# Output stage of a two-layer block on one core: a quarter of each strip's diagonal blocks made by ScalarE

## The chip, the cores and the metric

One Trainium2 chip, one of its cores, one launch. The metric is the device time of the whole kernel in microseconds. Time of the kernel before: median 7993.13 us of 3 runs (7982.27 to 8010.47).

## The reference

The reference takes 8 images of 128 channels by 64x64 pixels through two layers, each a convolution with normalisation and then a mixture of experts over the 32768 pixels as tokens. Layer 0 has an involution with a 7x7 window and 8 routed experts with a capacity; layer 1 a 3x3 convolution, and then four small experts whose gates come from a graph attention over 524288 edges (a softmax of the scores over the edges of each node, a layer norm, the best two of four experts, a softmax of these two). Only the end matters here:

```python
scores = _layernorm(agg, ln_gamma, ln_beta).reshape(M, HEADS, NUM_EXPERTS).mean(1)
topk_s, topk_i = jax.lax.top_k(scores, TOP_K)
w = jax.nn.softmax(topk_s, axis=-1)
for ei in range(NUM_EXPERTS):
    g = jnp.where(topk_i == ei, w, 0.0).sum(-1)
    hh = jax.nn.gelu(x @ W1[ei] + b1[ei], approximate=False)
    out = out + g[..., None] * (hh @ W2[ei] + b2[ei])
```

The result is `x + out`, token by token, stored with channels first.

## The kernel before

The kernel is one program of stages after one another: involution and routing, experts of layer 0, convolution and sort of the edges, edge states with the experts of layer 1, a join of partitions, and last `gates_and_output`, the stage of the change, which fills the time from about 7551 us to the end.

In this stage an image n (B = 8) has 4096 tokens, cut into 8 strips (LT = 8) of 512 tokens (NT); strip c of image n is step r = 8n + c, 64 steps in all. A strip has K1 = 4 groups of 128 tokens, and there are NE = 4 experts. The output of the experts, `ys`, lies in memory strip by strip, with the 128 tokens of a group on the partitions, then expert, group and channel. Weighting each token's column with its gate and adding the four experts is done on TensorE: for each group and expert a 128x128 block of `ye` is multiplied with a 128x128 diagonal matrix that holds the gates of the 128 tokens, and 16 such products are added up in PSUM (`share`, lines 2216 and 2221; line 2216 adds the experts' bias times gates, from `gt`). A float32 product stands in the trace as two matmul records, so a strip has 32 of line 2221 and 2 of line 2216.

Who does what:

- GpSimd (line 2193) gathers for each token the sums of its edges, `st`, by 256 indirect DMAs, 32 an image, and waits for nobody between them. `got[n]` tells that image n's are there.
- VectorE computes the gates (`node_gates`, lines 2274 to 2321), some 47 small chained operations an image. Three times an image it asks ScalarE for an answer (`asks`, `exped`): two exponentials (lines 2236, 2237), a square root (line 2239) and an exponential (line 2241). It also makes the 16 diagonals of a strip in one operation (`spread`, line 2327: the unit matrix, in PSUM, times the gates, 128x2048) and adds finished output to the image (`out`, line 2337, two strips behind).
- TensorE turns the image's gates (line 2205) and runs `share` for each strip.
- ScalarE gives the three answers and then copies the turned gates out of PSUM, four copies (line 2248).
- SP's queue loads `ye` (a ring of 6 strips, line 2174), loads images and stores them.

VectorE's order is written by hand: for each step r it runs `spread(r)`, then six operations of the gates of the next image, then `out(r - 2)`. The step of the gates that needs the gathered rows, line 2279, falls into strip 0; the three asks fall into strips 1, 3 and 6; the gates are complete in strip 7. The diagonals have three buffers (DEEP = 3): `spread(r)` waits until strip r - 3 is done on TensorE. PSUM has four banks for the strips. In image 7 there are no gates to compute for a next image. ScalarE's order is by images: the three answers for image n, then its copies.

Of the kernel before, what the change touches and what calls it, by code (L numbers as in the profile page):

```python
# [10 lines left out]
ACT = mybir.ActivationFunctionType  # L11
# [5 lines left out]
P = 128  # L17
B, H, W = 8, 64, 64
# [4 lines left out]
LT = HW // NT  # L23
# [921 lines left out]
NH, NE = 4, 4  # L945
# [698 lines left out]
K1 = NT // P  # L1644


def node_tables(nodes):

    flat = nodes[:].rearrange("p z c -> p (z c)")
    cut = NTL * ROW  # L1650
    return (flat[:, 0:cut].rearrange("p (t c) -> p t c", c=ROW),
            flat[:, cut:cut + NTL * NH].rearrange("p (t c) -> p t c", c=NH))
# [467 lines left out]
def gates_and_output(nc, x3, ys, y, res, nodes, ends, ident, w):  # L2120


    last_i, _, has = ends
    RING, DEEP, BANKS, LAG = 6, 3, 4, 2
    T = TILES
    with ExitStack() as ctx:
        sb = lambda n, s, d=F32: ctx.enter_context(nc.sbuf_tensor(f"f_{n}", s, d))
        sem = lambda n: ctx.enter_context(nc.semaphore(f"f_{n}"))
        acc = [ctx.enter_context(nc.psum_tensor(f"f_acc{i}", [P, NT], F32)) for i in range(BANKS)]
        bank = [ctx.enter_context(nc.psum_tensor(f"f_bank{i}", [P, NT], F32)) for i in range(2)]  # L2130
        unit = ctx.enter_context(nc.psum_tensor("f_unit", [P, NT], F32))
        xo = sb("xo", [P, 2, HW])
        ye = sb("ye", [P, RING, NE, NT])
        diag = sb("diag", [P, DEEP, K1 * NE, P])
        gt = sb("gt", [P, 2, K1, P])
        b2 = sb("b2", [P, P])
        mine = sb("mine", [P, T])
        strips, ranks = sb("strips", [P, LT]), sb("ranks", [P, K1])
        bias = sb("bias", [P, LT, P])
        g = sb("g", [P, B * T, NE])  # L2140
        st = sb("st", [P, B * T, RES])
        tr, td = node_tables(nodes)
        par = sb("par", [P, 3, HF])
        e4 = sb("e4", [P, NE])
        es, mh, mn, d0, d1, den = (sb(n, [P, T, NH]) for n in ("es", "mh", "mn", "d0", "d1", "den"))
        agg, tmp = sb("agg", [P, T, HF]), sb("tmp", [P, T, HF])
        hb, mean, var, m1, m2, i1 = (sb(n, [P, T]) for n in ("hb", "mean", "var", "m1", "m2", "i1"))
        made, consts, chain, asks, exped = (sem(n) for n in ("made", "consts", "chain", "asks", "exped"))
        got = [sem(f"got{n}") for n in range(B)]
        x_loaded = [sem(f"image_loaded{s}") for s in range(2)]  # L2150
        y_loaded = [sem(f"experts_loaded{s}") for s in range(RING)]
        gates_ready, gates_psum, gates_turned = sem("gates_ready"), sem("gates_psum"), sem("gates_turned")
        diag_ready, out_psum, out_ready = sem("diag_ready"), sem("out_psum"), sem("out_ready")
        stored = [sem(f"stored{s}") for s in range(2)]
        STEPS = B * LT
        block = ctx.enter_context(nc.Block())

        @block.sync
        def _(sp):
            def load(n):  # L2160
                sp.dma_start(xo[:, n % 2], x3[n]).then_inc(x_loaded[n % 2], 16)

            def store(n):
                sp.wait_ge(out_ready, LT * (n + 1))
                sp.dma_start(y[n], xo[:, n % 2]).then_inc(stored[n % 2], 16)

            sp.dma_start(b2[:], w["b2"]).then_inc(consts, 16)
            for k, n in enumerate(("b_gat", "ln_gamma", "ln_beta")):
                sp.dma_start(par[:, k], w[n].broadcast_to([P, HF])).then_inc(consts, 16)
            for r in range(STEPS):  # L2170
                n, t = divmod(r, LT)
                if r >= RING:
                    sp.wait_ge(out_psum, r - RING + 1)
                sp.dma_start(ye[:, r % RING], ys[r]).then_inc(y_loaded[r % RING], 16)
                if r in (1, 3):
                    load(r // 2)
                if t == 0 and n >= 2:
                    store(n - 2)
                if t == 3 and n >= 2:
                    sp.wait_ge(stored[n % 2], 16 * (n // 2))  # L2180
                    load(n)
            store(B - 2)
            store(B - 1)
            for s in range(2):
                sp.wait_ge(stored[s], 16 * (B // 2))
# [13 lines left out]
        @block.tensor  # L2199
        def _(pe):  # L2200
            def gates(n):
                pe.wait_ge(gates_ready, n + 1)
                if n >= 2:
                    pe.wait_ge(gates_turned, n - 1)
                nc.tensor.transpose(bank[n % 2][:, 0:P], g[:, n * T:(n + 1) * T].rearrange("p t e -> p (t e)"),
                                    ident[:]).then_inc(gates_psum, 1)

            def share(r):
                n, c = divmod(r, LT)
                pe.wait_ge(diag_ready, r + 1)  # L2210
                pe.wait_ge(y_loaded[r % RING], 16 * (r // RING + 1))
                if r >= BANKS:
                    pe.wait_ge(out_ready, r - BANKS + 1)
                if c == 0:
                    pe.wait_ge(gates_turned, n + 1)
                nc.tensor.matmul(acc[r % BANKS][:], bias[:, c], gt[:, n % 2].rearrange("p k j -> p (k j)"),  # L2216
                                 start=True, stop=False)
                for k in range(K1):
                    t = slice(k * P, (k + 1) * P)
                    for e in range(NE):  # L2220
                        mm = nc.tensor.matmul(acc[r % BANKS][:, t], ye[:, r % RING, e, t],  # L2221
                                              diag[:, r % DEEP, NE * k + e], start=False,
                                              stop=(k == K1 - 1 and e == NE - 1))
                mm.then_inc(out_psum, 1)

            pe.wait_ge(made, 5)
            for r in range(STEPS):
                if r % LT == 0:
                    gates(r // LT)
                share(r)  # L2230

        @block.scalar
        def _(act):
            for n in range(B):
                act.wait_ge(asks, 3 * n + 1)
                nc.scalar.activation(d0[:], d0[:], ACT.Exp)
                nc.scalar.activation(d1[:], d1[:], ACT.Exp).then_inc(exped, 1)
                act.wait_ge(asks, 3 * n + 2)
                nc.scalar.activation(var[:], var[:], ACT.Sqrt).then_inc(exped, 1)
                act.wait_ge(asks, 3 * n + 3)  # L2240
                nc.scalar.activation(m2[:], m2[:], ACT.Exp).then_inc(exped, 1)
                act.wait_ge(gates_psum, n + 1)
                if n == 0:
                    act.wait_ge(made, 4)
                if n >= 2:
                    act.wait_ge(out_psum, LT * (n - 1))
                for k in range(K1):
                    last = nc.scalar.activation(gt[:, n % 2, k], bank[n % 2][:, 0:P], ACT.Copy, scale=ranks[:, k:k + 1])
                last.then_inc(gates_turned, 1)

        @block.vector
        def _(dve):
            tt, ts = nc.vector.tensor_tensor, nc.vector.tensor_scalar
# [69 lines left out]
            def spread(r):  # L2323
                if r >= DEEP:
                    dve.wait_ge(out_psum, r - DEEP + 1)
                wide = [P, K1 * NE, P]
                tt(diag[:, r % DEEP], unit[:, 0:P].unsqueeze(1).broadcast_to(wide),  # L2327
                   g[:, K1 * r:K1 * (r + 1)].rearrange("p t e -> p (t e)").unsqueeze(2).broadcast_to(wide),
                   ALU.mult).then_inc(diag_ready, 1)

            def out(r):
# [18 lines left out]
            for r in range(STEPS):  # L2350
                n, t = divmod(r, LT)
                if t == 0:
                    for _ in turn:
                        pass
                    dve.wait_ge(gates_ready, n + 1)
                    turn = node_gates(n + 1) if n + 1 < B else iter(())
                spread(r)
                for _ in range(SHARE):
                    next(turn, None)
                if r >= LAG:  # L2360
                    out(r - LAG)
# [4 lines left out]
def metaformer(nc, x, y, w):  # L2366
# [12 lines left out]
    with ExitStack() as ctx:  # L2379
# [34 lines left out]
        edge_states(nc, passed, rows, srcs, cont, v, res, hn, ys, ident, w["conv"]["att_src"], w["gelu"], nodes, adst)  # L2414
        join_partitions(nc, res, dsts, endtab, ident)
        gates_and_output(nc, x3, ys, y, res, nodes, (last_i, first_i, has), ident, w["gates"])


# [35 lines left out]
```

## Time and profile before

| | |
|---|---|
| median of 3 runs | 7993.13 us |
| the profiled execution | 7991.42 us, its span 7989.7 us |
| output stage: first gather, first diagonals, last matmul starts | 7551.5, 7614.8, 7981.9 us |
| TensorE, VectorE, GpSimd, ScalarE busy over the whole span | 89%, 67%, 63%, 27% |
| VectorE's line 2327 | 64 times, 2283 ns each |

All times in the rows are microseconds from the span's start, of the one profiled execution. PE is TensorE's matmuls, PEld its weight loads, DVE VectorE, ACT ScalarE, POOL GpSimd, SPq the queue of SP. A name such as f_diag is the buffer `diag` of this stage. Matmul ends are modelled, so starts are the better guide on TensorE.

### The profile page before, as it was taken

Reading aid. Unit: us, or ns where it says so; the run is one execution under the profiler, and the core shown is the slowest. Engines: PE = TensorE matmul, PEld = TensorE weight load, DVE = VectorE, ACT = ScalarE, POOL = GpSimd, SP = SyncE. Lnnn points to the kernel's source line nnn. Section 1 sums busy time; section 2 is a strip of 40 time slices with the busy share of each in tenths; the row PEclk is TensorE's granted clock in tenths of the full one; section 3 lists DMA queues with packets and bytes.
Section 4 is the critical chain, followed back from the end, with each engine's and each line's share of the span. In section 5 each row is a group of like instructions: output and inputs, shape, how many; then the busy total and the mean of one; then the engine's idle time right before and its main releaser. Section 6 shows DMA issues by size and latency. Waiting matters only on the chain. (4 is left out here: it accounts for less than half of the span.)

```text
span 7989.7 us, 97304 instructions
## 1 busy us (share of the span) xinstructions
PE 7120.7 (89%) x34853; PEld 5221.1 (65%) x34853; DVE 5327.8 (67%) x7812; ACT 2136.4 (27%) x4196; POOL 5064.7 (63%) x4822
## 2 busy tenths in 40 slices
PE   8899895999599999399999999999999999999568
PEld 5677674666334444277777777777777777777467
DVE  6777664777755441277777777777767777777588
ACT  5666654444221221011111111111111111111110
POOL 2444344777546362677777777777777777777573
PEclk9999997999799999699999999999999999999889
DMA  6112111222213442811111111211111111111257
GB/s 180 59 58 88 57 55 59 86 59 59 92 58 92 78 70 45 70 45 42 42 42 43 41 43 44 50 42 42 42 42 42 42 42 42 42 42 43 82 198 270
DMA packets 467804, 533.45 MB, mean 67 GB/s; under 512 B 243904, under 2 KB 386686, under 8 KB 445826
## 3 DMA queue, kind: packets, MB, share of 16 engines
q1 hardware_dynamic: 298658, 327.93, 15.1%
q0 software_dynamic: 149632, 72.60, 7.1%
q10 hardware_dynamic: 19296, 130.03, 4.1%
q8 instruction: 134, 2.20, 0.1%
q14 instruction: 84, 0.69, 0.0%
HBM read 263.12 MB, written 278.84 MB: 68 GB/s over the span
## 5 line engine op out<-in xcount | busy, mean ns | idle before, releaser
L1882 POOL DMA_INDIRECT e_row<-rows_dram,e_idx x3328 | 3165.0, 951 | 1022.9 <-issue 1014.5
L1777 PE MATMUL e_found<-e_pieces,e_hot 128*128 128x512 f32 x12288 | 3043.4, 400 | 0.0
L1777 PEld LDWEIGHTS e_found<-e_pieces,e_hot 128*128 128x128 f32 x12288 | 2245.2, 188 | 498.5
L1914 DVE TENSOR_TENSOR e_hot<-e_spread,e_lows 128x1024 fp32r<-128x1024 f32 x770 | 935.3, 1215 | 300.8 <-PE e_spread L1763 294.3
L1939 DVE TENSOR_TENSOR e_prod<-e_found,e_pick 128x512 f32<-128x512 f32 x768 | 530.1, 690 | 799.3 <-PE e_found L1777 793.9
L1847 ACT ACTIVATE e_ex<-e_dx 128x512 f32<-128x512 f32 x64 | 38.5, 601 | 2929.7 <-DVEq L1975 2929.7
L1944 DVE TENSOR_REDUCE e_row<-e_prod 128x16 f32<-128x512 f32 x768 | 785.3, 1023 | 0.0
L811 POOL DMA_INDIRECT yb_dram<-b_y,b_home x320 | 547.2, 1710 | 207.4 <-issue 103.6
L1790 PE MATMUL e_bank<-e_h,e_w 128*128 128x512 f32 x1024 | 521.1, 634 | 173.0 <-ACT e_hid L1837 173.0
L312 POOL COPY a_xr<-a_xp 128x1573 f32<-128x1573 f32 x104 | 223.3, 2153 | 546.2 <-DVE a_xp L605 406.8
L1799 PEld LDWEIGHTS e_bank<-e_w,e_hid 128*128 128x128 f32 x4096 | 497.7, 195 | 100.9 <-issue 100.9
L1318 PE MATMUL c_conv<-c_xp,c_w 128*128 128x512 f32 x1152 | 519.8, 606 | 0.0
L1799 PE MATMUL e_bank<-e_w,e_hid 128*128 128x128 f32 x4096 | 495.5, 277 | 0.0
L1166 POOL DMA_INDIRECT v_dram<-c_ad,keep_first_i x256 | 257.7, 1007 | 354.2 <-ACT c_ad L1391 159.4
L319 POOL DMA_INDIRECT xb_dram<-a_xs,a_sidx x256 | 319.0, 1246 | 232.1 <-DVE a_sidx L662 161.1
L1790 PEld LDWEIGHTS e_bank<-e_h,e_w 128*128 128x128 f32 x1024 | 188.4, 200 | 365.4 <-ACT e_hid L1837 248.7
L444 PE MATMUL a_bank<-a_taps,a_shared 128*128 128x100 f32 x2704 | 382.5, 279 | 27.9 <-ACT a_so L509 17.8
L1763 PEld LDWEIGHTS e_spread<-keep_ident,e_code 128*128 128x128 f32 x1540 | 285.8, 189 | 182.1 <-DMA e_att<-in_conv_att_src 106.9
L1488 DVE TENSOR_TENSOR c_xs<-c_xs,c_rl 128x512 f32<-128x512 f32 x64 | 44.4, 694 | 537.0 <-ACT c_rl L1348 536.7
L1763 PE MATMUL e_spread<-keep_ident,e_code 128*128 128x128 f32 x1540 | 296.7, 274 | 117.3 <-DMA e_att<-in_conv_att_src 106.8
L1318 PEld LDWEIGHTS c_conv<-c_xp,c_w 128*128 128x128 f32 x1152 | 216.8, 192 | 281.9 <-issue 281.0
L1176 POOL DMA_INDIRECT keys<-dsts_dram,keep_last_i x256 | 261.4, 1021 | 213.3 <-DVE c_frst L1460 97.5
(393 smaller groups left out, 10118.4 us busy)
## 6 DMA issues: line engine op xcount, KB each, us to landing
ys_dram<-e_y ACTq DMA_DIRECT2D x64, 1024.0 KB, 3.9
f_ye<-ys_dram SPq DMA_DIRECT2D x64, 1024.0 KB, 5.6
e_row<-rows_dram,e_idx POOLq DMA_INDIRECT x3328
res_dram<-e_st ACTq DMA_DIRECT2D x64, 768.0 KB
xb_dram<-a_blanks SPq DMA_DIRECT2D x8, 2580.0 KB, 31.7
b_tok<-xb_dram SPq DMA_DIRECT2D x80, 258.0 KB, 2.7
a_xr<-in_x SPq DMA_DIRECT2D x8, 2048.0 KB, 9.7
a_xs<-in_x SPq DMA_DIRECT2D x8, 2048.0 KB, 8.4
```

The source lines that it names most:

```text
L319: nc.gpsimd.indirect_dma_start(xb, bass.IndirectOffsetOnAxis(ap=sidx[:, t:t + 1], axis=0), ht[:, t], None, bounds_check=SLOTS - 1, oob_is_ ...
L444: mm = nc.tensor.matmul(bank[6 + v % 2][:, (b - b0) * G * NOUT:(b - b0 + 1) * G * NOUT], xt[:, u % 3, z % 4, :], taps[:, z, :], start=True ...
L811: nc.gpsimd.indirect_dma_start(yb, bass.IndirectOffsetOnAxis(ap=home[:, n % 4, k:k + 1], axis=0), y[:, n % 2, k], None, bounds_check=M - 1 ...
L1318: mm = nc.tensor.matmul(convb[n % 2][:], w9[:, k], xp[:, i % 2, 8 * s + a:8 * s + a + 8, b:b + W], start=(k == 0), stop=(k == K3 * K3 - 1))
L1763: nc.tensor.matmul(spread[:], code[:, s, j:j + 1].broadcast_to([P, P]), ident[:], start=True, stop=True).then_inc(code_spread, 1)
L1777: mm = nc.tensor.matmul(found[k % 2][:].rearrange("p s c -> p (s c)"), hot[:, k % 2, g], pieces[:, q, g].rearrange("p s c -> p (s c)"), st ...
L1790: nc.tensor.matmul(bank[m % UPB][:], w1[:, e, f * P:(f + 1) * P], h[:, s], start=True, stop=True).then_inc(up_psum, 1)
L1799: mm = nc.tensor.matmul(bank[UPB + n % DNB][:, t], hid[:, n % 2, f, t], w2[:, n % NE, f], start=(f == 0), stop=(f == NF1 - 1))
L1882: nc.gpsimd.indirect_dma_start(row[:, s, u], None, rows, bass.IndirectOffsetOnAxis(ap=idx[:, s, u:u + 1], axis=0)).then_inc(gath[s], 16)
L1914: nc.vector.tensor_tensor(hot[:, k % 2], spread[:].unsqueeze(1).broadcast_to([P, HG, P]), lows[:].unsqueeze(2).broadcast_to([P, HG, P]), A ...
L1939: nc.vector.tensor_tensor(prod[:, k % 2], found[k % 2][:], pick[:, j].unsqueeze(2).broadcast_to([P, HS, HF]), ALU.mult).then_inc(masked, 1)
L1944: nc.vector.tensor_reduce(row[:, s, UP + j, 0:HF], prod[:, k % 2].rearrange("p s c -> p c s"), AX.X, ALU.add).then_inc(picked, 1)
```

## The change

VectorE's `spread` makes only the first 12 (OWN) of a strip's 16 diagonals, those of token groups 0 to 2. ScalarE makes the other four by four copies of the unit matrix `ident`, each scaled by a column of the gates. A new semaphore, `diag_act`, tells TensorE that they are there, and `share` waits for it too. ScalarE's order is now by strips: for each step it makes its diagonals (with the same wait on strip r - 3), at strip 0 it waits for the image's gates first and copies the turned gates after its diagonals, and the three answers for image n + 1 come after the diagonals of strips 1, 3 and 6. The answers for image 0 come first.

```diff
+    OWN = (K1 - 1) * NE
@@
             def share(r):
                 n, c = divmod(r, LT)
                 pe.wait_ge(diag_ready, r + 1)
+                pe.wait_ge(diag_act, r + 1)
@@ block.scalar
-            for n in range(B):
+            def first_exps(n):
                 act.wait_ge(asks, 3 * n + 1)
                 ...
+            def root(n):
                 act.wait_ge(asks, 3 * n + 2)
                 ...
+            def last_exp(n):
                 act.wait_ge(asks, 3 * n + 3)
                 ...
+            def turned(n):
                 act.wait_ge(gates_psum, n + 1)
                 ...
+            def spread(r):
+                if r >= DEEP:
+                    act.wait_ge(out_psum, r - DEEP + 1)
+                for e in range(NE):
+                    last = nc.scalar.activation(diag[:, r % DEEP, OWN + e], ident[:], ACT.Copy,
+                                                scale=g[:, K1 * r + K1 - 1, e:e + 1])
+                last.then_inc(diag_act, 1)
+
+            act.wait_ge(made, 2)
+            ASKED = {1: first_exps, 3: root, 6: last_exp}
+            act.wait_ge(made, 2)
+            for step in (first_exps, root, last_exp):
+                step(0)
+            for r in range(STEPS):
+                n, c = divmod(r, LT)
+                if c == 0:
+                    act.wait_ge(gates_ready, n + 1)
+                spread(r)
+                if c == 0:
+                    turned(n)
+                if n + 1 < B and c in ASKED:
+                    ASKED[c](n + 1)
@@ block.vector
-                wide = [P, K1 * NE, P]
-                tt(diag[:, r % DEEP], unit[:, 0:P].unsqueeze(1).broadcast_to(wide),
-                   g[:, K1 * r:K1 * (r + 1)].rearrange("p t e -> p (t e)").unsqueeze(2).broadcast_to(wide),
+                wide = [P, OWN, P]
+                tt(diag[:, r % DEEP, 0:OWN], unit[:, 0:P].unsqueeze(1).broadcast_to(wide),
+                   g[:, K1 * r:K1 * (r + 1)].rearrange("p t e -> p (t e)")[:, 0:OWN].unsqueeze(2).broadcast_to(wide),
                    ALU.mult).then_inc(diag_ready, 1)
```

## Rows read from the trace of the kernel before

**Rows 1.** The page's part 4: the chain that ended last, by line.
```profile
DVE f_diag L2327 1%; POOL f_st L2193 1%; DVE f_xo L2337 0%; PE f_acc L2221 0%; PE f_acc L2216 0%; DVE f_es L2307 0%; DVE f_den L2288 0%; DMA f_st<-res_dram,keep_last_i 0%; DVE f_agg L2305 0%; DVE f_agg L2293 0%; DVE f_agg L2291 0%; DVE f_agg L2304 0%; DVE f_tmp L2298 0%; DVE f_agg L2297 0%; DVE f_agg L2292 0%
```

**Rows 2.** Chain of waits, 7896 to 7950: start, duration, work; first TensorE piece.
```profile
7946.53 1.10 PE f_acc L2216 x2
```

**Rows 3.** Busy by engine (PE, PEld, DVE, ACT, POOL), clock, DMA share, GB/s.
```profile
7722.50:7767.00 44.50, 38.17 (x274) 33.03 (x274) 41.87 (x63) 4.68 (x10) 33.94 (x35) 0.96 0.81 292
```

**Rows 4.** VectorE in order of time: start, duration, line; brackets: idle before, releaser.
```profile
7678.39 0.29 DVE L2279 TENSOR_TENSOR f_mh<-f_st,keep_has 128x128 f32<-128x128 f32 x1 [0.54 <-DMA f_st<-res_dram,keep_last_i]
...
7722.74 0.29 DVE L2279 TENSOR_TENSOR f_mh<-f_st,keep_has 128x128 f32<-128x128 f32 x1
...
7896.38 0.29 DVE L2321 TENSOR_TENSOR f_g<-f_d 128x128 f32<-128x128 f32 x1
...
7900.24 0.29 DVE L2279 TENSOR_TENSOR f_mh<-f_st,keep_has 128x128 f32<-128x128 f32 x1
```

**Rows 5.** GpSimd in order of time: the last gathers of images 2 and 7.
```profile
7673.48 1.01 POOL L2193 DMA_INDIRECT f_st<-res_dram,keep_last_i  x1 [0.30 <-issue]
...
7879.40 1.05 POOL L2193 DMA_INDIRECT f_st<-res_dram,keep_last_i  x1 [0.30 <-issue]
```

**Rows 6.** The gathered rows' buffer: landing of all 256 gathers.
```profile
DMA to landing us min/median/max: 2.2/4.3/8.4
```

**Rows 7.** Groups by line: busy us, mean ns; the first two of 7700 to 7990.
```profile
L2327 DVE TENSOR_TENSOR f_diag<-f_unit,f_g 128x2048 f32<-128x2048 f32 x52 | 118.7, 2283 | 0.0
...
L2305 DVE TENSOR_TENSOR f_agg<-f_agg,f_par 128x512 f32<-128x512 f32 x6 | 4.2, 693 | 0.2
...
L1914 DVE TENSOR_TENSOR e_hot<-e_spread,e_lows 128x1024 fp32r<-128x1024 f32 x770 | 935.3, 1215 | 300.8 <-PE e_spread L1763 294.3
L1939 DVE TENSOR_TENSOR e_prod<-e_found,e_pick 128x512 f32<-128x512 f32 x768 | 530.1, 690 | 799.3 <-PE e_found L1777 793.9
...
L1837 ACT ACTIVATE e_hid<-e_bank,e_b 128x512 f32<-128x512 f32 x512 | 345.0, 687 | 136.5 <-PE e_bank L1790 135.7
```

**Rows 8.** ScalarE in order of time, image 6.
```profile
7901.09 1.15 ACT L2248 ACTIVATE f_gt<-f_bank,f_ranks 128x128 f32<-128x128 f32 x4 [9.01 <-PE f_bank L2205]
7904.67 0.31 ACT L2236 ACTIVATE f_d<-f_d 128x128 f32<-128x128 f32 x1 [2.43 <-DVE f_d L2283]
...
7905.19 1.28 ACT L2239 ACT_TABLE_LOAD   x1
7919.65 0.23 ACT L2239 ACTIVATE f_var<-f_var 128x32 f32<-128x32 f32 x1 [13.17 <-DVE f_var L2300]
...
7936.00 0.23 ACT L2241 ACTIVATE f_m<-f_m 128x32 f32<-128x32 f32 x1 [14.82 <-DVE f_m L2314]
```

**Rows 9.** ScalarE in the involution: a square root (487), then a copy (551).
```profile
339.10 0.68 ACT L487 ACTIVATE a_sq<-a_bank,a_eps 8x512 f32<-8x512 f32 x1
339.86 0.49 ACT L551 ACTIVATE a_shared<-a_bank 128x384 f32<-128x384 f32 x1
```

**Rows 10.** TensorE in order of time: first matmuls of strips 0, 1, 3 to 6.
```profile
7902.38 1.10 PE L2216 MATMUL f_acc<-f_gt,f_bias 128*128 128x512 f32 x2 [1.33 <-ACT f_gt L2248]
...
7906.89 1.02 PE L2216 MATMUL f_acc<-f_gt,f_bias 128*128 128x512 f32 x2
...
7917.20 1.13 PE L2216 MATMUL f_acc<-f_gt,f_bias 128*128 128x512 f32 x2 [1.28 <-DVE f_diag L2327]
...
7923.24 1.12 PE L2216 MATMUL f_acc<-f_gt,f_bias 128*128 128x512 f32 x2 [1.35 <-DVE f_diag L2327]
...
7929.89 1.62 PE L2216 MATMUL f_acc<-f_gt,f_bias 128*128 128x512 f32 x2 [1.95 <-DVE f_diag L2327]
...
7936.07 1.02 PE L2216 MATMUL f_acc<-f_gt,f_bias 128*128 128x512 f32 x2
```

**Rows 11.** Stretches as in rows 3, within strip 5 and behind it.
```profile
7930.50:7933.90 3.40, 3.40 (x15) 2.88 (x14) 3.26 (x6) 0.00 (x0) 0.00 (x0) 0.51 0.55 202
7934.00:7938.00 4.00, 4.00 (x33) 3.52 (x32) 3.53 (x9) 0.23 (x1) 0.00 (x0) 1.00 0.23 39
```

More of the change, by code:

```diff
@@ L2152, in gates_and_output @@
         gates_ready, gates_psum, gates_turned = sem("gates_ready"), sem("gates_psum"), sem("gates_turned")
+        diag_act = sem("diag_act")
         diag_ready, out_psum, out_ready = sem("diag_ready"), sem("out_psum"), sem("out_ready")
```

## The prediction

> **What bounds the kernel now.** Read first the page's chain by line: line 2327, with which VectorE builds the diagonal blocks of the output stage, heads it [rows 1]. Then the chain of waits in order of time over image 6: it goes along VectorE from strip to strip (block, gate steps, addition of an output strip), and only at 7946.53 does it change to TensorE, which then carries the eight strips of image 7 [rows 2]. The stage's table by stretches shows the same: from 7722.5 to 7767 VectorE is busy 41.87 of 44.50 us, TensorE 38.17, GpSimd 33.94, ScalarE 4.68 [rows 3]. So VectorE sets the pace of images 1 to 6, TensorE that of image 7.
>
> Now ask who stands close behind VectorE. In each image VectorE takes up the gathered rows of the next one at line 2279. In image 1 it waited 0.54 us for them (7678.39); in images 2 and 6 (7722.74, 7900.24) it did not [rows 4], nor in those between. That is a pace of (7900.24 - 7722.74)/4 = 44.4 us an image. GpSimd issues these gathers, 32 an image, without waiting for anybody: the last of image 2's starts at 7673.48, the last of image 7's, 160 gathers later, at 7879.40 [rows 5], so (7879.40 - 7673.48)/5 = 41.2 us an image. The first of these let VectorE go at 7678.39, 4.9 us after its start; landings of all gathers lie between 2.2 and 8.4 us, median 4.3 [rows 6]. GpSimd is thus only 3.2 us an image faster than VectorE. This is the number that decides here.
>
> **The change part by part.** VectorE's block shrinks from 16 diagonals (2048 elements) to 12 (1536). Line 2327 takes 2283 ns for 2048; the nearest other sizes are 1215 ns for 1024 and 690 ns for 512 [rows 7]. By the first pair the quarter is worth (2283 - 1215)/2 = 534 ns, by the second (2283 - 690)/3 = 531 ns, and in plain proportion 571 ns. I take 0.534, for it is read between sizes of the same engine and type; 0.53 to 0.57 are the ends. Per image that is 8 x 0.534 = 4.27 us, and VectorE alone would then run at 44.4 - 4.3 = 40.1 us.
>
> ScalarE gets four copies a strip of 128x128 with a scale read from memory. The same form, at line 2248, takes 1.15 us for four in a row, reading PSUM; an activation of this size from SBUF lasts 0.31, so four without any overlap 1.24 [rows 8]. I take 1.15, beginning when VectorE's own 1.75 us begin or earlier (the wait, that strip r-3 is done, is the same). It ends first and costs TensorE nothing. ScalarE's busy time goes from 4.7 to some 13 us an image, of 41.
>
> The order by strips is what could spoil this, so each place is weighed. Strip 1's ask (first two exponentials): ScalarE must by then have done the gates' copies of line 2248 and the diagonals of strips 8n and 8n+1. Today it waits 2.43 us for that ask [rows 8]. It gets one set of copies more after the gates (1.15), and VectorE comes 3 x 0.53 = 1.6 us sooner relative to TensorE on the way from strip 5, plus 0.53 in strip 1 itself; against that stand the wait for the gathers (1.1 us, below) and the clock (1.67, below). 2.43 - 1.15 - 2.13 + 1.1 = 0.3 us are left without the clock, 1.9 with it. The asks of strips 3 and 6 are met after a wait of 13.17 and 14.82 us today; in front of each there now stand one strip's copies and a table load, 1.28 us [rows 8], together 2.43, begun with VectorE's block of 1.75 or before, and VectorE has gate steps to do behind the block before it asks. No further table loads: after a square root with its table, copies follow with no load between [rows 9]. At an image's head the diagonals of strip 8n come before the gates' copies; the gates are ready over 4 us before their transpose reaches ScalarE (7896.67 against 7901.09) [rows 4, 8], so ScalarE is through by then. Queued behind ScalarE's new waits are only these answers, and VectorE waits for them. TensorE gets one more wait a strip, already met; nearest rows: a strip entered on a wait has first matmuls of 1.10 us, one entered without of 1.02 [rows 10]. I take 0 since the wait is met, at most 0.1 a strip, of which 8 count.
>
> What is late next. VectorE freed runs into the gathers. Image 0 is bound by them anyway, so nothing is won before 7678.39. From there the arrival of image 7's gathers counts: 7879.40 + 4.9 = 7884.3 in place of 7900.24, a gain of **15.9 us** (VectorE alone would give 40 blocks x 0.534 = 21.4 and be there at 7878.9 if none had made it wait; at 40.1 us against 41.2 it comes 1.1 us early each time). With landings of 2.2 or 8.4 us the term is 18.6 or 12.4. SP's loads go out sooner as TensorE runs faster; the DMA engines are busy 0.81 now [rows 3] and would be 0.81 x 44.5/41.2 = 0.87, which is why I keep the upper landing in the range. After that point VectorE has strips 1 to 5 of image 6 before it hands over: 5 x 0.534 = **2.7 us**.
>
> From strip 5 on TensorE has no slack: started at 7929.89 by VectorE, it runs strips 5, 6, 7, the gates and then image 7 [rows 10]. What VectorE wins in strips 6 and 7 is lost, as its diagonals merely lie ready. But strip 5 itself lasts 6.18 us (7929.89 to 7936.07) where the strip after the gates, 7902.38 to 7906.89, lasts 4.51: its first part ran with a granted clock of 0.51, the lower level of 1.2 GHz, and it was back at 1.00 by 7934 [rows 10, 11]. What TensorE did before: it stood idle 1.28, 1.35 and then 1.95 us; after the first two its first matmuls lasted 1.13 and 1.12, after the third 1.62 us, so after the first two the clock stayed [rows 10]. The third gap becomes 1.95 - 0.53 = 1.42 us, nearer to 1.35 than to 1.95, so I take it that the clock stays up: **1.67 us** more. [...]
>
> **The sum:** 15.9 + 2.7 + 1.7 = 20.3 us off the profiled execution's 7991.42 (span 7989.7), so 7971.1. The median of the three runs is 1.71 higher at 7993.13; 7993.13 - 20.3 = **7972.8**.
>
> **Rivals.**
> (a) The clock still falls at strip 5: 18.6 us, 7974.5. For it: the gap stays the longest of the three.
> (b) The gathers don't bind, since their landing shortens or GpSimd speeds up when VectorE is less busy: 45 blocks x 0.534 = 24.0, + 1.67 = 25.7 us, 7967.4. Against it: 7879.40 is a time that no wait on VectorE sets.
> (c) ScalarE answers late at strip 1 or the crowded DMA engines land the gathers at 8.4 us: 12.4 + 2.7, with or without the clock, less up to 1 us: 14 to 17 us, some 7978. It decides if strip 1's slack of 0.3 us is used up and the gathers' wait behind it doesn't hide it.
> (d) Slower: VectorE and ScalarE don't truly run side by side when both write the diagonals. The place is the block of each strip; the price 1.15 us of copies in series against 0.53 saved, +0.62 on 45 strips, +28 us, 8021. It decides from the point at which over 0.53/1.15 = 46% of the copies' time stops VectorE. Against it: in the experts' loop an operation of 512 elements takes VectorE 690 ns with 512 activations of 687 ns on ScalarE in the same stretch, and an operation of 512 elements here, beside an idle ScalarE, takes 693 [rows 7]. The Trainium skill, "ScalarE: Activation LUTs", section "Rules for kernel authors", gives products to VectorE as the faster engine; the rows agree on the price (1.15 against 0.53) and the rule would decide only if the two stood in series.
> (e) The block doesn't get shorter, or its time is hidden: 0 us, 7993.
>
> **How the numbers follow.** Forecast 0.53, (a) 0.20, (b) 0.08, (c) 0.10, (d) 0.04, (e) 0.05. The likeliest gives 7972.8. The three runs of the kernel before lie from 7982.27 to 8010.47, so a median of a few runs can be some 10 us off; 7972.8 with landing bounds (2.6 down, 3.6 up) and that scatter gives 7960 to 7986, and (c) and part of (e) widen it to 7992. About 0.3%, 24 us, is what a measurement of this kernel can tell from no change. The forecast of 20 us lies just inside: with a scatter of 10 us a third of it, and of (a) and most of (b), would read as faster by more. Faster 0.30, same 0.65, slower 0.05.
>
> **What would show it.** Line 2327 at 1.75 us; four copies of 1.0 to 1.15 us a strip on ScalarE, ended before VectorE's; line 2279 waiting about 1 us for gathers in images 1 to 6, at steps of 41.2; 7884 for the last; no clock below 1.00 in strip 5; TensorE beginning image 7 at 7926 (7946.53 - 20.3). Wrong if line 2279 never waits in images 2 to 6 (then b), if line 2285 or the gates' copies wait longer than 1 us (then c), or if other VectorE operations lengthen (then d).

## The result, and the profile after

| | before | after |
|---|---|---|
| median of 10 runs | 7994.51 us (7982.27 to 8010.47) | 7980.97 us (7967.63 to 7995.39) |
| ratio, 95% interval | 1 | 0.9979 (0.9971 to 0.9988) |
| profiled execution's span | 7989.7 us | 7976.0 us |
| first gather of the stage to start of the last strip | 7551.47 to 7977.62: 426.2 us | 7553.48 to 7963.89: 410.4 us |

The kernel is 0.21% faster, some 17 us by the ratio (10 to 23 by its interval) and 13.5 by the two medians; 20.3 were forecast. The last row of the table is the sharper ruler: this stage starts at another time in every execution, whatever the kernel, and its own length hardly varies (410.4 and 410.5 us in two profiled executions of the kernel after). By it the change is worth 15.7 us.

The chain of waits of the kernel after, from 7700 to 7900, summed by line of the program, and its last wait for gathered rows ("issue" is the time between two gathers in which GpSimd waits for nothing that the profile shows):

```profile
by line: POOL f_st L2195 70.1%; issue 21.7%; DMA f_st<-res_dram,keep_last_i 3.9%; DVE f_diag L2359 1.7%; DVE f_xo L2369 0.7%; DVE f_den L2320 0.5%; DVE f_agg L2321 0.3%; ACT f_d L2239 0.2%; DVE f_mn L2313 0.2%; DVE f_mh L2311 0.2%; DVE f_d 
...
7882.96 7.76 DMA f_st<-res_dram,keep_last_i
```

The path has changed its engine. Before, it ran along VectorE's blocks in these images; now it is GpSimd, gather after gather, up to the last gather's start at 7882.96 and the landing of its rows. The page's part 4 says it in its first line, where line 2327 stood [rows 1]:

```profile
POOL f_st L2195 3%; PE f_acc L2224 0%; PE f_acc L2219 0%; DVE f_diag L2359 0%; DMA f_st<-res_dram,keep_last_i 0%; DVE f_xo L2369 0%; ACT f_gt L2257 0%; DVE f_es L2339 0%; DVE f_den L2320 0%; DVE f_agg L2325 0%; DVE f_agg L2329 0%; DVE f_tmp L2322 0%; DVE f_tmp L2330 0%; DVE f_agg L2324 0%; DVE f_agg L2323 0%
```

VectorE in order of time, the line that takes up the gathered rows (2279 before, 2311 now), images 1 to 6, answering to [rows 4]; and the last gathers of images 2 and 7, answering to [rows 5]:

```profile
7681.54 0.29 DVE L2311 TENSOR_TENSOR f_mh<-f_st,keep_has 128x128 f32<-128x128 f32 x1 [5.72 <-DMA f_st<-res_dram,keep_last_i]
7724.07 0.29 DVE L2311 TENSOR_TENSOR f_mh<-f_st,keep_has 128x128 f32<-128x128 f32 x1 [2.49 <-DMA f_st<-res_dram,keep_last_i]
7766.02 0.29 DVE L2311 TENSOR_TENSOR f_mh<-f_st,keep_has 128x128 f32<-128x128 f32 x1 [1.84 <-DMA f_st<-res_dram,keep_last_i]
7806.88 0.29 DVE L2311 TENSOR_TENSOR f_mh<-f_st,keep_has 128x128 f32<-128x128 f32 x1 [0.74 <-DMA f_st<-res_dram,keep_last_i]
7848.78 0.29 DVE L2311 TENSOR_TENSOR f_mh<-f_st,keep_has 128x128 f32<-128x128 f32 x1 [1.87 <-DMA f_st<-res_dram,keep_last_i]
7890.81 0.29 DVE L2311 TENSOR_TENSOR f_mh<-f_st,keep_has 128x128 f32<-128x128 f32 x1 [2.02 <-DMA f_st<-res_dram,keep_last_i]
```

```profile
7676.12 0.95 POOL L2195 DMA_INDIRECT f_st<-res_dram,keep_last_i  x1 [0.30 <-issue]
...
7882.96 0.95 POOL L2195 DMA_INDIRECT f_st<-res_dram,keep_last_i  x1 [0.30 <-issue]
```

In this execution VectorE waits in every image where it waited in none of images 2 to 6 before. (In the second profiled execution of the kernel after it waited 5.75, 2.53, 2.28, 0, 0.55 and 3.18 us in images 1 to 6.) And the distance from the last gather's start to line 2311 has grown: 5.4 us in image 1 (7681.54 - 7676.12), 7.85 in image 6.

The groups of the stage from 7700 on: name, shape, count, busy time, mean ns of one:

```profile
L2359 DVE TENSOR_TENSOR f_diag<-f_unit,f_g 128x1536 f32<-128x1536 f32 x52 | 91.0, 1750 | 0.0
L2264 ACT ACTIVATE f_diag<-keep_ident,f_g 128x128 f32<-128x128 f32 x207 | 64.0, 390 | 33.3 <-DVE f_g L2353 17.7 <-PE f_acc L2224 15.5
```

VectorE's block takes 1.75 us where it took 2.28 [rows 7]. Four copies take 1.26 to 1.28 us on ScalarE. Its order, image 5 to 6, answering to [rows 8]:

```profile
7881.50 0.23 ACT L2248 ACTIVATE f_m<-f_m 128x32 f32<-128x32 f32 x1 [9.75 <-DVE f_m L2346]
7881.64 1.26 ACT L2264 ACTIVATE f_diag<-keep_ident,f_g 128x128 f32<-128x128 f32 x4
7885.83 1.28 ACT L2264 ACTIVATE f_diag<-keep_ident,f_g 128x128 f32<-128x128 f32 x4 [2.94 <-DVE f_g L2353]
7889.62 1.14 ACT L2257 ACTIVATE f_gt<-f_bank,f_ranks 128x128 f32<-128x128 f32 x4 [2.51 <-PE f_bank L2207]
7890.64 1.28 ACT L2264 ACTIVATE f_diag<-keep_ident,f_g 128x128 f32<-128x128 f32 x4
7894.71 0.31 ACT L2239 ACTIVATE f_d<-f_d 128x128 f32<-128x128 f32 x1 [2.79 <-DVE f_d L2315]
```

ScalarE is never what is late: it has 2.79 us to spare at strip 1's ask, 9.75 at strip 6's, 2.51 before the gates' transpose reaches it. TensorE waits 1.32 us for the turned gates at the head of an image, as before (1.33). TensorE in strips 3 to 6 of image 6, answering to [rows 10]:

```profile
7906.18 1.13 PE L2219 MATMUL f_acc<-f_gt,f_bias 128*128 128x512 f32 x2 [1.74 <-DVE f_diag L2359]
7911.69 1.12 PE L2219 MATMUL f_acc<-f_gt,f_bias 128*128 128x512 f32 x2 [0.82 <-DVE f_diag L2359]
7917.80 1.13 PE L2219 MATMUL f_acc<-f_gt,f_bias 128*128 128x512 f32 x2 [1.41 <-DVE f_diag L2359]
7922.34 1.02 PE L2219 MATMUL f_acc<-f_gt,f_bias 128*128 128x512 f32 x2
```

Strip 5 lasts 4.54 us (7917.80 to 7922.34) where it lasted 6.18. The stretches show why: granted clock 1.00 (the third number from the end of a row), the upper level of 2.4 GHz, where it was 0.51, near the lower of 1.2 GHz [rows 11]. The first row lies within strip 5, the others show image 5's and image 6's whole pace:

```profile
7917.80:7921.00 3.20, 3.20 (x23) 2.72 (x24) 2.99 (x8) 0.00 (x0) 0.00 (x0) 1.00 0.75 300
...
7848.80:7890.80 42.00, 36.59 (x273) 31.99 (x273) 37.39 (x63) 14.10 (x43) 26.92 (x27) 1.00 0.85 311
7890.80:7932.80 42.00, 36.60 (x274) 32.02 (x274) 39.45 (x64) 14.23 (x43) 0.00 (x0) 1.00 0.80 304
```

VectorE idles more (it is busy 37.39 of 42.00 us in image 5, against 41.87 of 44.50 [rows 3]); the DMA engines' share went from 0.81 to 0.85 and 0.80 in images 5 and 6, ScalarE's busy time from 4.68 to 14.10 us an image.

### The profile page after: what moved, and what is told of

It is laid out like the page before. It is cut to its first block and busy times, and to the rows that moved or that the text cites. A ratio compares the mean times of both kernels' runs of the same rounds, so it can differ in the third digit from the quotient of the medians.

```text
span 7976.0 us, 97622 instructions
## 1 busy us (share of the span) xinstructions
PE 7108.2 (89%) x34853; PEld 5210.9 (65%) x34853; DVE 5300.0 (66%) x7812; ACT 2210.8 (28%) x4452; POOL 5067.1 (64%) x4822
## 5 line engine op out<-in xcount | busy, mean ns | idle before, releaser
L1914 DVE TENSOR_TENSOR e_hot<-e_spread,e_lows 128x1024 fp32r<-128x1024 f32 x770 | 935.9, 1215 | 301.5 <-PE e_spread L1763 288.4
L312 POOL COPY a_xr<-a_xp 128x1573 f32<-128x1573 f32 x104 | 224.5, 2164 | 543.0 <-DVE a_xp L605 406.4
```

The lines of the kernel that those rows point to most:

```text
L1914: nc.vector.tensor_tensor(hot[:, k % 2], spread[:].unsqueeze(1).broadcast_to([P, HG, P]), lows[:].unsqueeze(2).broadcast_to([P, HG, P]), A ...
```

## The experiments

In the table, "stage" is the time from the first gather's start to the last strip's start on TensorE, in the profiled execution; "to rows" ends at the start of line 2311 (or what answers to it) in image 6, "tail" is the rest. The ratio is to the kernel before, by all runs.

| kernel | stage | to rows | tail | ratio (95% interval) |
|---|---|---|---|---|
| before | 426.2 | 348.8 | 77.4 | 1 |
| after | 410.4 | 337.3 | 73.1 | 0.9979 (0.9971 to 0.9988) |
| after, once more | 410.5 | 337.5 | 73.1 | 0.9970 (0.9958 to 0.9982) |
| fewer gathers, before | 405.6 | 328.2 | 77.4 | 0.9967 (0.9955 to 0.9980) |
| fewer gathers, after | 375.9 | 302.8 | 73.1 | 0.9929 (0.9918 to 0.9941) |
| copies to a spare buffer | 426.2 | 348.8 | 77.4 | 0.9996 (0.9987 to 1.0005) |
| eight copies | 406.5 | 336.1 | 70.4 | 0.9965 (0.9951 to 0.9979) |
| two copies | 414.0 | 339.5 | 74.6 | 0.9986 (0.9977 to 0.9995) |
| no image loads | 406.9 | 333.8 | 73.1 | 0.9979 (0.9969 to 0.9990) |
| image loads in halves | 406.4 | 333.4 | 73.1 | 0.9970 (0.9958 to 0.9982) |
| wait one strip later | 406.8 | 335.4 | 71.4 | 0.9979 (0.9970 to 0.9988) |
| all three together | 404.1 | 335.1 | 69.0 | 0.9962 (0.9949 to 0.9975) |
| all three, once more | 403.4 | 334.4 | 69.0 | 0.9972 (0.9962 to 0.9981) |

**Is it the gathers that cap the change?** The cause was taken away in both kernels: a quarter of the gathers is left out, and the rows that are not fetched are zero, so both kernels return other gates for those tokens.

```diff
-                for t in range(n * T, (n + 1) * T):
+                for t in [t for t in range(n * T, (n + 1) * T) if t % 4 != 3]:
@@ VectorE's wait for got[n] (GpSimd's own at the end likewise)
-                dve.wait_ge(got[n], 16 * T)
+                dve.wait_ge(got[n], 12 * T)
@@ ahead of node_gates(0)
+            link(nc.vector.memset(st[:].rearrange("p (q four) c -> p q four c", four=4)[:, :, 3], 0.0))
```

Expected of the kernel before with fewer gathers:

> The kernel before, with every fourth gather of the output stage left out (24 of 32 an image; the rows not fetched are set to zero once by VectorE at the stage's start, so the gates of those tokens are others). GpSimd's pace falls from 41.2 to some 31 us an image. Theory (before, VectorE is the bound and GpSimd stands 3.2 us an image behind it): only the first two images win, as VectorE's long waits at line 2279 shrink: image 1's rows come about 20 us sooner, and the 0.54 us wait goes: 20.5 us faster than before, 7974, and 44.4 us an image as before. Rival (GpSimd already paces the kernel before): 10 us an image faster, 60 to 80 us in all.

and of the kernel after:

> The kernel after with the same fourth of the gathers left out. Theory (GpSimd's gathers cap the kernel after): with the cap gone VectorE's whole saving shows. From image 0's strip 1 to image 6's strip 5 there are 53 blocks x 0.534 = 28.3 us, and 1.7 for the clock: 30 us faster than the run with few gathers of the kernel before, about 7944; VectorE does 40.1 us an image and never waits at line 2311 from image 1 on. Rival (something else caps it, ScalarE's order, or TensorE): the difference stays near the 14 to 17 us seen with all gathers, 7957 to 7960.

Measured: 7977.92 us (median of 6) and 7947.44 (6), a difference of 30.5; stages 405.6 and 375.9 us, a difference of 29.7. The kernel before won 20.6 us in its stage, all of it in the first two images. The kernel after wins 34.5. Its line 2311 from image 1 to 5:

```profile
7665.71 0.29 DVE L2311 TENSOR_TENSOR f_mh<-f_st,keep_has 128x128 f32<-128x128 f32 x1
7705.87 0.29 DVE L2311 TENSOR_TENSOR f_mh<-f_st,keep_has 128x128 f32<-128x128 f32 x1
7746.02 0.29 DVE L2311 TENSOR_TENSOR f_mh<-f_st,keep_has 128x128 f32<-128x128 f32 x1
7786.19 0.29 DVE L2311 TENSOR_TENSOR f_mh<-f_st,keep_has 128x128 f32<-128x128 f32 x1
7826.25 0.29 DVE L2311 TENSOR_TENSOR f_mh<-f_st,keep_has 128x128 f32<-128x128 f32 x1
```

No bracket, so no wait; (7826.25 - 7665.71)/4 = 40.1 us an image, the pace that VectorE was forecast to have alone. So the change is worth 30 us when the gathers don't stand behind VectorE, and with all of them about half of that is left. The rival that ScalarE's order or TensorE caps it is out.

**ScalarE's part alone.**

```diff
-    OWN = (K1 - 1) * NE
+    OWN = K1 * NE
@@
+        other = sb("other", [P, DEEP, NE, P])
@@ ScalarE's spread(r)
-                    last = nc.scalar.activation(diag[:, r % DEEP, OWN + e], ident[:], ACT.Copy,
+                    last = nc.scalar.activation(other[:, r % DEEP, e], ident[:], ACT.Copy,
```

> ScalarE's half of the change alone: order by strips, its four copies a strip and TensorE's second wait are there, but the copies go to a buffer that nobody reads, and VectorE still makes all 16 diagonals. Theory (ScalarE's work is beside all else): as before, 0 +- 3 us. Rival d (VectorE and ScalarE don't run side by side when both write): 1.26 us x 45 to 53 strips, 57 to 67 us slower. Rival c (ScalarE's answers or the gates' copies come late): 1 to 10 us slower, with longer waits at line 2317 or before the gates' copies.

Measured: 0.9996 (0.9987 to 1.0005), stage 426.2 us as before. VectorE's block beside ScalarE's copies, over 7700 to 7990 of this kernel:

```profile
L2360 DVE TENSOR_TENSOR f_diag<-f_unit,f_g 128x2048 f32<-128x2048 f32 x52 | 118.7, 2284 | 0.0
L2265 ACT ACTIVATE f_other<-keep_ident,f_g 128x128 f32<-128x128 f32 x204 | 63.6, 390 | 38.7 <-DVE f_g L2354 21.1 <-PE f_acc L2225 17.6
```

2284 ns against 2283 [rows 7]: the two engines run side by side. Copies, order by strips and the second wait of TensorE cost nothing that can be seen. Here the copies go to another buffer than VectorE's block; that writing the same one costs nothing either is seen in the kernel after, whose block takes 1750 ns where 1749 were worked out. Rivals c (its ScalarE half) and d are out.

**A larger and a smaller dose.** Eight of the diagonals, and two:

```diff
-    OWN = (K1 - 1) * NE
+    OWN = (K1 - 2) * NE
@@ ScalarE's spread(r)
-                for e in range(NE):
-                    last = nc.scalar.activation(diag[:, r % DEEP, OWN + e], ident[:], ACT.Copy,
-                                                scale=g[:, K1 * r + K1 - 1, e:e + 1])
+                for k in range(K1 - 2, K1):
+                    for e in range(NE):
+                        last = nc.scalar.activation(diag[:, r % DEEP, NE * k + e], ident[:], ACT.Copy,
+                                                    scale=g[:, K1 * r + k, e:e + 1])
```

> The change taken further: ScalarE makes eight of the sixteen diagonals (some 2.4 us a strip), VectorE eight (2283 - 2 x 534 = 1.22 us). Theory (gathers cap images 1 to 6): nothing more is won up to line 2311 of image 6; behind it strips 1 to 5 give 5 x 0.534 = 2.7 us, for which TensorE's idle time of 1.74 + 0.82 + 1.41 us there is enough: 2 to 3 us faster than the kernel after, and line 2311 waits some 4 us more an image (6 in place of 2). Rival (VectorE's blocks still set the pace): another 45 x 0.534 = 24 us faster than the kernel after. Rival (ScalarE becomes late): slower than the kernel after.

```diff
-    OWN = (K1 - 1) * NE
+    OWN = (K1 - 1) * NE + 2
@@ ScalarE's spread(r)
-                for e in range(NE):
-                    last = nc.scalar.activation(diag[:, r % DEEP, OWN + e], ident[:], ACT.Copy,
+                for e in range(2, NE):
+                    last = nc.scalar.activation(diag[:, r % DEEP, NE * (K1 - 1) + e], ident[:], ACT.Copy,
```

> Half the dose of the change: ScalarE makes two of the sixteen diagonals, VectorE fourteen (1792 elements, 2283 - 267 = 2.02 us). Theory (GpSimd's pace of 41.2 to 41.4 us an image is a floor): VectorE alone runs at 44.4 - 8 x 0.267 = 42.3 us an image, still above the floor, so line 2311 doesn't wait in images 2 to 6 and the whole of what is saved shows: 45 x 0.267 = 12.0 us from the stage's first gather to the last strip, against 15.7 for the kernel after, which saves twice as much work. Rival (no floor; what the kernel after lacked of 24 went elsewhere, in proportion): half of 15.7, 8 us. The clock: TensorE's longest gap, ahead of strip 5, becomes 1.95 - 0.27 = 1.68 us. If the length of this gap decides, strip 5 is either 6.2 long as before (fallen) or 4.5 (stayed, another 1.7 us); the kernel after had gaps of 1.92 and 2.43 us behind which the clock stayed, so I expect that it stays: 13.7 us.

Eight copies: stage 406.5, 3.9 us less than after, of which 2.7 are the tail (73.1 to 70.4) as expected and 1.3 lie before it, where the rows were taken up 6.6 us after the last gather's start in place of 7.85:

```profile
7879.01 0.29 DVE L2312 TENSOR_TENSOR f_mh<-f_st,keep_has 128x128 f32<-128x128 f32 x1 [5.94 <-DMA f_st<-res_dram,keep_last_i]
```

VectorE waits 5.94 us where it waited 2.02: what is saved on blocks is waited for here. Two copies: stage 414.0, 12.1 us less than before. Half the work moved gives 12.1, all of it 15.7, twice of it 19.7. Up to the start of line 2311 in image 6, which is what the gathers bound, the three doses give 9.3, 11.4 and 12.7 us: the floor shows in them. In images 3 to 6 of the two copies' kernel line 2311 doesn't wait:

```profile
7729.08 0.33 DVE L2311 TENSOR_TENSOR f_mh<-f_st,keep_has 128x128 f32<-128x128 f32 x1 [1.54 <-DMA f_st<-res_dram,keep_last_i]
7771.38 0.29 DVE L2311 TENSOR_TENSOR f_mh<-f_st,keep_has 128x128 f32<-128x128 f32 x1
7813.66 0.29 DVE L2311 TENSOR_TENSOR f_mh<-f_st,keep_has 128x128 f32<-128x128 f32 x1
7855.94 0.29 DVE L2311 TENSOR_TENSOR f_mh<-f_st,keep_has 128x128 f32<-128x128 f32 x1
7897.99 0.29 DVE L2311 TENSOR_TENSOR f_mh<-f_st,keep_has 128x128 f32<-128x128 f32 x1
```

(7897.99 - 7771.38)/3 = 42.2 us an image, 42.3 expected. I had expected no wait in image 2; it waited 1.54 us there, its rows being taken up 7.5 us after their last gather's start, and the sum came to 12.1 in place of 13.7. At strip 5 of images 3 to 6 the clock stayed up, behind gaps of 1.69 to 1.71 us.

**Why do the rows arrive later?** In the kernel after SP issues an image load of 2 MB just ahead of the last gather, 1.9 to 3.7 us in images 2 to 6; in the kernel before it came 0.3 to 13.1 us behind it:

```profile
7881.01 0.43 SPq L2163 DMA_DIRECT2D f_xo<-x_dram  x1
...
7882.96 0.95 POOL L2195 DMA_INDIRECT f_st<-res_dram,keep_last_i  x1 [0.30 <-issue]
```

While these rows of image 7 are on their way the DMA engines are full, which they are not in image 1, where 5.4 us were enough (the last two numbers of a row: DMA share, GB/s):

```profile
7676.10:7681.50 5.40, 4.08 (x31) 3.39 (x30) 0.00 (x0) 2.29 (x8) 4.16 (x5) 1.00 0.60 208
7883.00:7890.80 7.80, 6.58 (x54) 5.87 (x52) 5.59 (x11) 2.46 (x9) 0.91 (x1) 1.00 1.01 418
```

Two runs on this. First without the loads of images 2 to 7 (the images are then added to what lies in the buffer):

```diff
-                if t == 3 and n >= 2:
-                    sp.wait_ge(stored[n % 2], 16 * (n // 2))
-                    load(n)
@@ in out(r), strip 0
-                    dve.wait_ge(x_loaded[n % 2], 16 * (n // 2 + 1))
+                    dve.wait_ge(x_loaded[n % 2], 16)
+                    if n >= 2:
+                        dve.wait_ge(stored[n % 2], 16 * (n // 2))
```

> The kernel after with the six loads of images 2 to 7 (2 MB each) left out, so that these images are added to what lies in the buffer; the stores stay. In the kernel after, line 2311 of images 3 to 7 starts 6.7 to 7.9 us after the last gather's start, and SP issues an image load about 2 us before that gather (7881.01 against 7882.96). Theory (the gathers land late because they queue behind the image load, which VectorE's lockstep with GpSimd has moved onto them): 2.5 to 4.5 us in place of 6.7 to 7.9, so 3 to 5 us faster than the kernel after. Rival (it is the strips' loads of 1 MB, or the gathers' own queue): still 6.5 to 8 us, and the time of the kernel after.

Then with the loads in halves, later (each half has its semaphore, for which VectorE waits ahead of strips 0 and 4; the two loads of images 0 and 1 are halved too, at their old place):

```diff
@@ SP's queue
-            def load(n):
-                sp.dma_start(xo[:, n % 2], x3[n]).then_inc(x_loaded[n % 2], 16)
+            def load(n, h):
+                c = slice(h * (HW // 2), (h + 1) * (HW // 2))
+                sp.dma_start(xo[:, n % 2, c], x3[n][:, c]).then_inc(x_loaded[n % 2][h], 16)
@@
-                if t == 3 and n >= 2:
-                    sp.wait_ge(stored[n % 2], 16 * (n // 2))
-                    load(n)
+                if t in (4, 6) and n >= 2:
+                    if t == 4:
+                        sp.wait_ge(stored[n % 2], 16 * (n // 2))
+                    load(n, t // 2 - 2)
```

> The kernel after with each image load cut into two halves of 1 MB, issued one strip and three strips later than the whole load was. Nothing is left out. Theory (gathers queue behind the image load): the first half is then issued after the last gather of each image, line 2311 starts 2.5 to 5 us after the last gather's start, 2 to 4 us faster than the kernel after. Rival (the strips' loads do it): no change of the 6.7 to 7.9 us. Rival (the first half comes too late): line 2369 of strip 0 waits for it, and the time is that of the kernel after or slower.

From the last gather's start to line 2311, images 2 to 6: after 6.7, 7.4, 6.7, 7.3, 7.85 us; without the loads 5.4, 5.4, 5.7, 4.7, 4.8; in halves 5.5, 5.4, 5.4, 5.6, 4.6 (5.4, 5.4, 5.7, 4.8 and the first four of the halves with a wait; the other two without, so there the rows came earlier still). Stages 3.5 and 4.0 us shorter than after, with the same tail of 73.1. So the image load is what made the rows later, by 1.0 to 2.6 us in images 2 to 5 and by 3 in the last, the one that counts. The stage alone shows it: by the whole time the kernel without the loads (0.9979) can't be told from the kernel after. It isn't all of the landing: I had put 2.5 to 4.5 us without the load and 2.5 to 5 with the halves, and 4.7 to 5.7 and 4.6 to 5.6 remained. In the same traces the rows of images 0 and 1, during whose last gathers the DMA engines were busy 0.1 and 0.3 of the time, are there 2.3 to 2.5 us after their last gather's start. What holds the rest, the strips' loads of 1 MB being the nearest thing, was not tried.

**Where the tail begins.**

```diff
-            SHARE = 6
+            SHARE = (3, 7, 7, 7, 7, 7, 7, 7)
-                for _ in range(SHARE):
+                for _ in range(SHARE[t]):
```

> The kernel after with the gates' operations of the next image shared out as 3, 7, 7, 7, 7, 7, 7 over the strips, so that the wait for the gathers stands in strip 1 of an image, behind its block, and no longer in strip 0. Theory (the last gather's arrival starts the tail, and what VectorE does behind it is the path): one block and one addition less (1.75 + 0.69 us) stand between line 2311 of image 6 and the diagonals of strip 5, against one gate operation more (0.3): 2.1 us faster than the kernel after; GpSimd's pace of 41.2 to 41.4 us stays. Rival (TensorE is the path in the tail): no gain.

Tail 71.4 against 73.1: 1.7 us where 2.1 were expected. The stage won 3.6, since its rows also came 1.9 sooner, of which 1.0 is the landing (6.8 in place of 7.85) and 0.9 GpSimd's own time; that part wasn't foreseen. In this kernel the image loads go out 5.3 us and more ahead of the last gathers, and the rows are taken up 5.5 to 5.7 us behind them in images 2 to 5, 6.8 in image 6: less than with a load 2 to 4 us ahead.

**Together.** Half the diagonals on ScalarE, the loads in halves and the later wait:

> half_copies, image_halves and late_wait in one kernel. Theory: their gains over the kernel after add up until TensorE has no gap left in images 6 and 7. From line 2311 of image 6 on, TensorE has at least strips 2 to 7 of image 6 and all of image 7, 14 x 4.43 + 1.6 = 63.6 us, and the kernel after takes 7963.89 + 4.1 - 7890.81 = 77.2 us from there. Half the copies 2.7, halves 2 to 4, late wait 2.1, in sum 7 to 9 us faster than the kernel after, if ScalarE's 2.4 us a strip never stand in the way. Rival (some of them share one and the same gap): 4 to 5 us.

and once more, with the kernel after beside it on the same chip:

> The kernel after, unchanged, beside the two others on one chip. The stage from the first gather to the last strip's start takes 410 +- 2 us against 426 before; line 2311 starts 6.5 to 8 us after the last gather's start from image 3 on; 14 to 18 us faster than before.

> The kernel with half the diagonals on ScalarE, the image loads in halves and the wait for the gathers one strip later, unchanged, beside the kernel after on one chip. The stage takes 403 +- 2 us; 7 to 8 us faster than the kernel after. Rival (the difference of the earlier run was scatter): the same time as the kernel after.

The stage takes 404.1 and 403.4 us against 410.4 and 410.5, so 6.3 and 7.1 us less, where 7 to 9 and then 7 to 8 were expected; the tail is 69.0 both times, 4.1 less (2.7 and 1.7 were the single gains), and the rows come 2 to 3 us sooner. A likely reason for the missing part, which no run tested: in this kernel the first half of each image load stands 2.7 to 5.7 us ahead of the last gather again, where it stood 0.7 to 1.2 us behind it in the kernel with halves alone. In the whole time this can't be told: 7981.03 us (median of 10) against 7978.12 (6) for the kernel after beside it, 0.9972 and 0.9970 to the kernel before. It beats the kernel before; that it beats the kernel after is shown by the stage alone. The kernel after kept its stage (410.5) but not the rest of what was expected of it: it was 24 us faster than before by the ratio (14 to 34) in place of 14 to 18, and its rows were taken up 8.2, 7.2, 6.5 and 8.6 us after their last gather's start in images 3 to 6, in place of 6.5 to 8.

## Why the prediction was right, and where it was off

- **What bounds the kernel.** Right: GpSimd's gathers, whose pace is 3.2 us an image shorter than VectorE's, were named as the wall, and they are. With fewer gathers the gain is 30 us, with all of them 16.
- **VectorE's saving.** 0.534 us a block forecast, 2283 - 1750 = 533 ns measured (the row of 1215 ns writes another type, fp32r, than said, which did no harm: the row of 690 ns gave 0.531); VectorE's own pace 40.1 us forecast, 40.1 in the run with fewer gathers.
- **ScalarE's part.** 1.15 us taken, 1.24 as the upper bound; 1.26 to 1.28 measured, slightly over it: a copy with its scale read from memory takes 390 ns, not the 310 of the exponential beside which I put it. It made no difference. Strip 1's slack was put at 1.9 us with the clock up and is 2.79; no table load was added to the two an image. The spare-buffer run shows all this at 0 cost.
- **Arrival of image 7's rows: the term that was mis-sized.** I put 7884.3, 332.8 us after the first gather, a gain of 15.9; measured were 7890.81, 337.3 us after it, a gain of 11.4. Of the 4.5 us missing, 2.95 are the landing (7.85 in place of 4.9) and 1.55 GpSimd's own time between first and last gather (329.5 in place of 327.9). The 4.9 was read where VectorE had waited, in image 1, at a moment when no image load was in flight. Once VectorE is in step with GpSimd, its strips, and with them SP's loads, fall on the same place of each image, and that place is the last gather. I had kept 8.4 us as an end of the range and named crowded DMA engines, but didn't ask which transfer is issued at that time. The run without image loads takes the rows up 4.8 us after their last gather's start, the one with halves 4.6: the 2.95 us are the image load's. GpSimd's 1.55 are for the most part not, for its own time is still 329.0 us without the loads and 328.8 with halves, 1.1 and 0.8 more than before; what makes them was not followed.
- **Behind the arrival.** 2.7 + 1.67 = 4.3 forecast; the tail went from 77.4 to 73.1. Both terms are right: 2.66 us up to the start of strip 5, 1.64 in strip 5.
- **The clock.** It stayed up at strip 5 in all images, with the gap at 1.41 to 1.45 as worked out (1.42). The reason given is weaker than it looked (see below), so this term is in part luck.
- **Sum.** 11.4 + 4.3 = 15.7 us by the stage, 13.7 by the two spans because this stage happened to begin 2.0 us later, 13.5 by the two medians, 17 by the ratio. The landing bounds around the sum should read 2.7 down and 3.5 up. What came about is the second half of rival (c), landings near 8.4 us with the clock up, which was put at 14 to 17 us; (c) had a chance of 0.10 and the main line, whose 20.3 is 4.6 us too much by the stage, 0.53. That the median of 7980.97 lies within the range says little, for the range of 7960 to 7992 is wider than the whole gain; the stage, the pace of 40.1 us and the tail are what bear the mechanism out.
- **The other rivals.** (a) fell with the clock at 1.00 in strip 5. (b) fell with the waits at line 2311, and only the kernel with fewer gathers reaches its pace. (d) fell with the spare buffer, (e) with the block of 1750 ns and the stage 15.7 us shorter.

## What to carry to other kernels

When an engine that sets the pace is relieved, look first for the one that is next and what its own pace is: the gain per round is at most the difference of the two paces (3.2 us here), not what was taken off (4.3), and a smaller dose may bring much of it (12.1 of 15.7 us with half the work moved, some 1.6 of either being the clock's). Ask then in what phase the two will run locked together, and which transfers fall on that phase: here a landing time read in the old phase (4.9 us) was no measure of the new one (7.85). In a long kernel judge such a change by its own stage, from a fixed mark to a fixed mark: here twice 410.4 and 410.5 us, while the whole time scatters by 28.

## What the runs showed of the hardware

- The length of a gap doesn't decide alone whether TensorE's clock falls. In the kernel before it fell after the gaps of 1.95 to 1.99 us ahead of strip 5 (not after one of 1.91 in image 1), in the run with two copies after two of 2.18; the stretch behind the first of these has a granted clock of 0.53:

```profile
7701.50:7705.00 3.50, 3.50 (x11) 2.47 (x12) 3.07 (x6) 1.14 (x5) 2.58 (x4) 0.53 0.98 316
```

  In the kernel after it stayed at 1.00 behind two gaps of 1.92 and even one of 2.43 us:

```profile
7684.93 1.13 PE L2219 MATMUL f_acc<-f_gt,f_bias 128*128 128x512 f32 x2 [2.43 <-DVE f_diag L2359]
...
7685.00:7688.00 3.00, 3.00 (x21) 2.52 (x22) 2.25 (x7) 2.56 (x10) 2.39 (x3) 1.00 0.63 243
```

  So the prediction's "nearer to 1.35 than to 1.95" gave the right answer, but it isn't a rule. What else counts is open.
- Most of the scatter of the whole time comes from ahead of this stage: its first gather started between 7538 and 7577 us in the profiled executions, while the last gather of the edge stage started between 7468 and 7485. The time between the two was 56 us in one run of all three changes together and 92 in the run with halved image loads, whose traces show different amounts of the edge stage's work still to do on TensorE and VectorE when its gathers end. Why, was not followed.
